# Rebuilding the spectral mixing stage of a Fourier block: swapped operands of the mixing products, quarter-width results, weights in the activation buffer, results scattered inside the chip

**Trace summary.** How to read it: one execution, slowest core, us unless ns; L and a number is a source line. 1 busy time by engine, 2 the same in 40 slices (tenths; PEclk the granted TensorE clock), 3 DMA queues, 4 the chain that set the end, 5 groups by cost and what they waited for, 6 DMA issues and landing times. The chain is left out here.

```text
span 1272.6 us, 22506 instructions
## 1 busy us (share of the span) xinstructions
PE 1114.9 (88%) x7072; PEld 905.8 (71%) x7072; DVE 879.9 (69%) x2183; ACT 665.2 (52%) x1299; POOL 347.9 (27%) x351
## 2 busy tenths in 40 slices
PE   2634799999754899999989999999999889999998
PEld 1224788888522788888876776767767668889997
DVE  6626465555437788887776877969969867766665
ACT  2421334344133565666667757756664346676555
POOL 4564011001008200000013743734716621111110
PEclk9665677878567899999999999999999879999999
DMA  8653999996172000000010000000000000001001
GB/s 245 146 133 76 178 174 201 198 182 122 31 202 65 1 1 0 0 0 0 0 44 1 1 1 1 1 1 1 1 1 1 1 1 25 25 26 36 25 25 37
DMA packets 153073, 70.22 MB, mean 55 GB/s; under 512 B 117968, under 2 KB 145392, under 8 KB 153008
## 3 DMA queue, kind: packets, MB, share of 16 engines
q1 hardware_dynamic: 129208, 47.38, 18.2%
q10 hardware_dynamic: 19232, 9.18, 3.8%
q0 software_dynamic: 4576, 12.93, 3.5%
HBM read 43.91 MB, written 18.87 MB: 49 GB/s over the span
## 5 line engine op out<-in xcount | busy, mean ns | idle before, releaser
L1129 PE MATMUL L_conv_ps<-w2hl,L_conv_hhi 128*128 128x384 f32 x768 | 229.0, 366 | 1.3 <-DVE X L1025 1.3
L939 ACT ACTIVATE L_conv_hf<-L_conv_ps,L_conv_b 128x512 f32<-128x512 f32 x192 | 132.1, 688 | 175.0 <-PE L_conv_ps L1110 170.2
L1129 PE MATMUL L_conv_ps<-w2hl,L_conv_hlo 128*128 128x192 f32 x768 | 188.6, 252 | 0.0
L1015 DVE TENSOR_TENSOR L_conv_hlo<-L_conv_hf,L_conv_hhi 128x512 fp32r<-128x512 f32 x192 | 129.4, 688 | 84.5 <-ACT L_conv_hhi L948 81.5
L1521 PE MATMUL sc_ps<-sc_hi,wh 128*128 128x512 f32 (+1 forms) x440 | 161.0, 438 | 3.4 <-ACT sc_prod L1303 3.2
L1129 PEld LDWEIGHTS L_conv_ps<-w2hl,L_conv_hhi 128*128 128x128 f32 x768 | 144.7, 188 | 4.6 <-DVE X L1025 2.1
L1521 PE MATMUL sc_ps<-sc_hi,wl 128*128 128x512 f32 (+1 forms) x440 | 147.8, 392 | 0.0
L1129 PEld LDWEIGHTS L_conv_ps<-w2hl,L_conv_hlo 128*128 128x128 f32 x768 | 146.6, 191 | 0.0
L449 ACT ACTIVATE cross<-psF 32x192 f32<-32x192 f32 x136 | 43.8, 322 | 175.1 <-PE psF L667 165.9
L1376 DVE TENSOR_TENSOR sc_prod<-sc_ps,sc_gate 128x512 f32<-128x512 f32 x168 | 110.2, 680 | 15.1 <-PE sc_ps L1521 15.1
L948 ACT ACTIVATE L_conv_hhi<-L_conv_hf 128x512 fp32r<-128x512 f32 x192 | 116.3, 622 | 0.0
(11 more groups left out here) (139 smaller groups left out, 2313.8 us busy)
## 6 DMA issues: line engine op xcount, KB each, us to landing
row_bufs<-in_L_conv_w SPq DMA_DIRECT2D x16, 576.0 KB
Wt<-in_L_conv_w SPq DMA_DIRECT2D x14, 576.0 KB
X<-in_x POOLq DMA_DIRECT2D x8, 768.0 KB, 6.0
rows_spectrum<-row_bufs SPq DMA_DIRECT2D x32, 192.0 KB, 3.3
d<-rows_spectrum SPq DMA_DIRECT2D x8, 768.0 KB, 4.9
S<-xh ACTq DMA_DIRECT2D x64, 96.0 KB
rows_mixed<-d POOLq DMA_DIRECT2D x32, 192.0 KB, 5.9
d<-rows_mixed SPq DMA_DIRECT2D x8, 768.0 KB, 8.5
```

Of the source, the lines that this page charges most:

```text
L939: nc.scalar.activation(hf[:, m % 3, :], ps[:, RB + m % 2, :], gelu, bias=b1[:, m:m + 1]).then_inc(act1, 1)
L1015: nc.vector.tensor_tensor(hlo[:, m, :], hf[:, m % 3, :], hhi[:, m, :].bitcast(F32), ALU.subtract).then_inc(h_lo, 1)
L1129: mm = pe.matmul(o, x, w, start=(m == 0 and n == 0), stop=(m == MT - 1 and n == 1), skip_group_check=True)
```

**Old kernel.**

| what | value |
|---|---|
| time, median of 3 runs | 1276.27 us (1276.23 to 1278.8) |
| the profiled execution: its time / its span | 1273.96 us / 1272.6 us |
| TensorE busy with products | 1114.9 us, 88% of the span |
| VectorE / ScalarE / GpSimd busy | 879.9 / 665.2 / 347.9 us |
| first row transforms, first mixing product, end of the mixing products | 15.9 us, 117.8 us, 341.9 us |
| start of `inverse_rows` / first transpose of the MLP | 366.0 us / 396.4 us |
| moved by DMA | 70.22 MB in 153073 packets, 117968 of them under 512 B |

**Task.**

```python
residual = x
xn = _layernorm(x, norm1_w, norm1_b)
xf = jnp.fft.rfft2(xn.astype(jnp.float32), axes=(1, 2), norm='ortho')
xf = xf.reshape(B, h, w // 2 + 1, NB, BS)
o1 = jnp.einsum('bhwni,hwnio->bhwno', xf, w1c) + b1c
o1 = jax.lax.complex(jax.nn.relu(o1.real), jax.nn.relu(o1.imag))
xs = jnp.fft.irfft2(o1.reshape(B, h, w // 2 + 1, C), s=(h, w), axes=(1, 2), norm='ortho')
xm = _layernorm(xs, norm2_w, norm2_b)
hdn = jax.nn.gelu(xm @ mlp_w1 + mlp_b1, approximate=False)
return xs + residual + hdn @ mlp_w2 + mlp_b2
```

**Change tried.**

- The mixing product is turned round: the mixing weights (24 columns, real or imaginary part apart) are loaded, and `S` (64 columns) is streamed. Real and imaginary parts are summed in PSUM by a second product, so that a unit has 128 products; their results lie in four groups of partitions, 0, 32, 64 and 96. There are 17 units, the odd frequency taking one full unit.
- `S` has three planes (negated imaginary, real, imaginary). VectorE and ScalarE write the last two from PSUM with a scale that is zero off the block (`spread`, 8 instructions each); GpSimd makes the negated plane from SBUF. The DMA that spread, ScalarE's cross copies, VectorE's sums and the separate ReLU go; ScalarE rectifies 128x512 pieces of PSUM, VectorE transposes.
- The mixing weights go into four ring buffers inside X, which is loaded again from DRAM at the end. Stores of the row spectrum and scatters of the mixed rows are written with contiguous rows; the latter go straight to `XS` in SBUF, in two portions per group, and the second DRAM array goes.
- The MLP bias is added to x in the MLP by GpSimd, no longer in the Fourier stage.

Most removed lines are left out below; they stand in the kernel above.

```diff
...
-        F1 = nc.dram_tensor("rows_spectrum", [W, H, B, C], F32, kind="Internal").ap()
-        F2 = nc.dram_tensor("rows_mixed", [B, H, W, C], F32, kind="Internal").ap()
+        F1 = nc.dram_tensor("rows_spectrum", [P, TPB, B * C], F32, kind="Internal").ap()
...
+        Wt = [X[0:HALF + NH, NT // RING * r:NT // RING * (r + 1), :].rearrange("p a c -> p (a c)").rearrange(
+            "p (k h o r) -> p k h o r", k=2, h=H, o=BS) for r in range(RING)]
+        spectrum = [sb("spectrum0", [P, 3 * NH * B * 2 * H]), sh.spectrum]
+        S = [spectrum[k][0:HALF + NH, :].rearrange("p (a n b f) -> p a n b f", a=3, n=NH, b=B) for k in range(2)]
...
+        units = [(0, 0), (0, 1), None] + [(g, s) for g in range(1, NG) for s in range(2)]
+        UNITS = len(units)
+        last_of = [2] + [2 * g + 2 for g in range(1, NG)]
...
+            for u in range(UNITS):
+                r = u % RING
+                if u >= RING:
+                    sp.wait_ge(mixed, 2 * (u - RING + 1))
+                for k in range(2):
+                    s, at = (k, WF - 1) if units[u] is None else (units[u][1], 2 * units[u][0] + k)
+                    into = Wt[r][:, k].rearrange("p h o r -> p h (o r)")
+                    sp.dma_start(into[0:HALF], w_v[s, at]).then_inc(w_in[r], 16)
+                    sp.dma_start(into[HALF:HALF + NH], b_v[s, at]).then_inc(w_in[r], 16)
...
+            def again(u):
+                r = u % RING
+                for k in (2 * r, 2 * r + 1):
+                    sp.dma_start(X[:, B * k:B * (k + 1), :], x_v[k]).then_inc(sh.x_back[r], 16)
+            for u in range(UNITS - RING, UNITS):
+                sp.wait_ge(mixed, 2 * (u + 1))
+                if u == UNITS - 2:
+                    for dst, src in sh.mlp_loads("L0_conv_"):
+                        sp.dma_start(dst, src).then_inc(sh.raw_in, 16)
+                again(u)
...
+                pool.dma_start(F1[:, k, :], d1[k % 2].rearrange("p b c -> p (b c)")).then_inc(f1_out[k % 2], 16)
...
+            def negate(u):
+                pool.wait_ge(spread_v, spread_by["v"][u])
+                pool.wait_ge(spread_a, spread_by["a"][u])
+                nc.gpsimd.tensor_scalar(S[u % 2][0:HALF, 0], S[u % 2][0:HALF, 2], -1.0, None, ALU.mult).then_inc(negated, 1)
+            def scatter(g, half):
+                if half == 0:
+                    pool.wait_ge(d3_v, 2 * (g + 1))
+                    pool.wait_ge(d3_a, 2 * (g + 1))
+                for k in range(TPB // 2 * half, TPB // 2 * (half + 1)):
+                    pool.dma_start(XS[g:P:NG, B * k:B * (k + 1), :].rearrange("p b c -> p (b c)"),
+                                   d3[g % 2][k:P:TPB, :]).then_inc(sh.rows_in[g % 2][k], 16)
+            vectors = sh.vector_loads()
+            for u in range(UNITS):
+                negate(u)
+                sh.load_vectors(pool, vectors[4 * u:4 * (u + 1)])
+                for g in range(NG):
+                    if u in (last_of[g] + 4, last_of[g] + 5):
+                        scatter(g, u - last_of[g] - 4)
...
+            def rectify(u):
+                if u >= 2:
+                    act.wait_ge(turned, u - 1)
+                for q in range(2):
+                    act.wait_ge(mixed, 2 * u + q + 1)
+                    nc.scalar.activation(
+                        Y[u % 2][:, :, :, 8 * q:8 * q + 8].rearrange("p m r h -> p h r m"),
+                        ps[:, 2 * (u % 2) + q, :].rearrange("p (h r m) -> p h r m", h=8, r=2), ACT.Relu).then_inc(relu, 1)
+            def inverse_out(g, half):
+                j = 2 * half + 1
+                act.wait_ge(inv_done, 4 * g + j + 1)
+                if g >= 2 and half == 0:
+                    for k in range(TPB):
+                        act.wait_ge(sh.rows_in[g % 2][k], 16 * (g // 2))
+                nc.scalar.activation(d3[g % 2][:, 384 * j:384 * j + 384], ps[:, 7, 0:384], ACT.Copy).then_inc(d3_a, 1)
...
+            def spread(u):
+                dve.wait_ge(hdft, u + 1)
+                if u >= 2:
+                    dve.wait_ge(mixed, 2 * (u - 1))
+                v = ps[0:HALF, col_bank(u), :].rearrange("p (b r f) -> p r b f", b=B // 2, r=2)
+                for cut, of in slots(u):
+                    for part, n in itertools.product((2, 1), range(NH)):
+                        scale = gm[:, of, n:n + 1]
+                        nc.vector.tensor_scalar(S[u % 2][0:HALF, part, n, 0:B // 2, cut], v[:, int(part != 1), :, cut], scale,
+                                                None, ALU.mult).then_inc(spread_v, 1)
+                if u < 2:
+                    dve.wait_ge(spread_v, spread_by["v"][u] - NH)
+                    dve.wait_ge(spread_a, spread_by["a"][u])
+                    for n in range(NH):
+                        nc.vector.tensor_scalar(S[u][0:HALF, 1, n, :, 0], S[u][0:HALF, 1, n, :, 0], dc[:, u, n:n + 1],
+                                                None, ALU.add).then_inc(spread_v, 1)
+            def turn(u):
+                dve.wait_ge(relu, 2 * (u + 1))
+                if units[u] is None:
+                    into = Zn[:, :, :, :]
+                else:
+                    g, s = units[u]
+                    passed(dve, inv_done, 4 * (g - 1))
+                    into = Z[g % 2][:, :, s, :, :]
+                nc.vector.transpose(into.rearrange("p b n o -> p n b o"),
+                                    Y[u % 2][:, :, :, :].rearrange("p m r h -> p m (r h)")).then_inc(turned, 1)
...
+            def columns(u):
+                g = 0 if units[u] is None else units[u][0]
+                pe.wait_ge(d2_in[g % 2], 16 * (g // 2 + 1))
+                if u >= 2:
+                    spread_done(0 if u == 2 else u - 1)
+                at = col_bank(u)
+                for b in range(B):
+                    bank, col = at + b // 4, P * (b % 4)
+                    if units[u] is None:
+                        for s in range(2):
+                            out = ps[0:HALF, bank, col:col + P].rearrange("p (r f) -> p r f", r=2)[:, :, H * s:H * (s + 1)]
+                            mm = pe.matmul(out, d2[0][:, b, HALF * s:HALF * (s + 1)], fwd_h0[:, P:], start=True, stop=True)
                     else:
+                        s = units[u][1]
+                        mm = pe.matmul(ps[0:HALF, bank, col:col + P], d2[g % 2][:, b, HALF * s:HALF * (s + 1)],
+                                       fwd_h0[:, 0:P] if g == 0 else fwd_h[:, :], start=True, stop=True)
+                mm.then_inc(hdft, 1)
...
+            def products(u):
+                r = u % RING
+                pe.wait_ge(w_in[r], 64 * (u // RING + 1))
+                spread_done(u)
+                if u == 0:
                     pe.wait_ge(ones_in, 32)
+                for hl in range(H // 2):
+                    q, col = hl // 8, 2 * NH * B * (hl % 8)
+                    if hl % 8 == 0 and u >= 2:
+                        pe.wait_ge(relu, 2 * (u - 2) + q + 1)
+                    for part in range(2):
+                        for j in range(4):
+                            k, h = j // 2, H // 2 * (j % 2) + hl
+                            mm = pe.matmul(ps[H * j:H * j + BS, 2 * (u % 2) + q, col:col + 2 * NH * B],
+                                           Wt[r][:, k, h, :, part],
+                                           S[u % 2][:, 1 - part:3 - part, :, :, k * H + h].rearrange("p a n b -> p (a n b)"),
+                                           start=(part == 0), stop=(part == 1), skip_group_check=True)
+                    if hl % 8 == 7:
+                        mm.then_inc(mixed, 1)
...
+            columns(0)
+            columns(1)
+            for u in range(UNITS):
+                products(u)
+                if u + 2 < UNITS:
+                    columns(u + 2)
+                for g in range(NG):
+                    if u == last_of[g] + 1:
+                        inverse(g, 0)
+                    elif u == last_of[g] + 2:
+                        inverse(g, 1)
...
-                if XS is None:
-                    for k in range(GT):
-                        nc.gpsimd.tensor_tensor(X[:, GT * i + k, :], X[:, GT * i + k, :], b2[:, :],
-                                                ALU.add).then_inc(biased, 1)
-                else:
+                for k in range(GT):
+                    nc.gpsimd.tensor_tensor(X[:, GT * i + k, :], X[:, GT * i + k, :], b2[:, :],
+                                            ALU.add).then_inc(biased if XS is None else based, 1)
+                if XS is not None:
+                    pool.wait_ge(based, GT * (i + 1))
                     tiles = bass.ds(GT * i, GT)
                     nc.gpsimd.tensor_tensor(X[:, tiles, :], X[:, tiles, :], XS[:, tiles, :], ALU.add).then_inc(biased, GT)
+            if XS is not None:
+                for back in sh.x_back:
+                    pool.wait_ge(back, 2 * 16)
...
```

More of the change, by code:

```diff
@@ L51, in dft_tables, with order @@
     eye = np.eye(HH)
-    fwd_w, inv_w = np.kron(eye, fw), np.kron(eye, iw)
+    def order(shape, axes):
```

(275 more changed lines are left out.)

375 lines of the change are left out of this document (126 added, 249 removed).

**After the run.** The edit saved 2.7% of the run time.

The kernel after takes 1241.55 us (1237.6 to 1245.14, 4 runs), against 1276.25 us: a ratio of 0.9726 with a 95% interval of 0.969 to 0.9762. The forecast was 1264 us.

A forecast was written before the change was run, and what follows sets the result against it. The prediction took the order of TensorE's program to bound the stage of mixing products. Its terms, -3 (units) -10 (start) -4 (tail) +5 (MLP), summed to about -12 us, giving 1264 us with a range from 1222 to 1345.

The forecast's parts named there:

- the whole start of the stage: Fourier stage before the first mixing product: without GpSimd's bias pass that product should come some 10 us sooner.
- The price of the products: Mixing products on TensorE: 24 loaded columns instead of 64 give an estimated 29 ns a pair, 7.4 us a unit.
- may overlap: Mixing products: each streams 64 columns into a quarter of the array, so neighbours may run at once; no separate size given.
- the pace does not follow the granted clock: Old mixing products: a load-and-multiply pair takes 57.5 ns at an average granted clock of 0.87 and at 0.50.
- The rival, that a pair keeps 57.5 ns whatever it loads: Mixing products: 256 pairs take 14.7 us, a unit 19.2 us, the time about 1365 us; no chance of its own.
- The rival of half the clock: New mixing stage: a granted clock of half throughout puts the time near 1310 us; no chance of its own.
- The tail without the second DRAM trip: End of the Fourier stage: dropping the second DRAM trip saves about 4 us.
- The MLP: Start of the MLP: VectorE works slower beside GpSimd's added work, costing about 5 us.
- The units: Mixing stage: 17 units of 13 us, 221 us instead of 224 us for 18 units, a term of -3 us.

**Why the time fell by three times what was forecast.**

**The main cause lies ahead of the mixing products, not in them.** The change takes GpSimd's pass of 64 bias additions out of the Fourier stage. In the kernel before, one VectorE addition of 8 elements per partition, which TensorE and the first product waited for, stood from 91.8 to 110.5 us until that pass ended. With this pass alone moved into the MLP the addition took 0.23 us, the first product came 18.3 us earlier, and the kernel took 1256.99 us against 1273.98: 17.0 of the 34.7 us. The prediction had seen that the pass goes, but gave 10 us to the whole start of the stage, where 23.9 us were gained (first product at 94.0 instead of 117.8 us). This is the term that was mis-sized. A row of the profile had the price: two additions of 8 elements with a mean of 9490 ns, one of them the 18.75 us.

The Trainium skill, page "SBUF — State Buffer", section "Who interferes with whom", says that VectorE in a two-port mode and GpSimd share a pair of ports, and that the second to come is blocked for the whole instruction of the first. The trace agrees that VectorE is blocked by GpSimd, and that the PSUM-reading operations beside it (0.44 us each) are not; whether the addition ran in such a mode, no run shows. But it was blocked for some 34 GpSimd instructions in a row (64 of them take 35.55 us), not for one, and here the measurement decides.

**The second part of the start was not in the forecast at all.** ScalarE issued the first mixing weights from its own queue in the middle of the row transforms, and stood 13.1 and 6.7 us behind it. With these loads moved to SyncE's queue alone, the first transform along the height came 10.1 us earlier and the time fell by 5.8 us (ratio 0.9923 to 0.9967). The change issues them from SyncE too; its own first transform came 6.4 us earlier, with more weights loaded beside the rows. The two moves tried alone give 17.0 and 5.8 us; that the rest of the 34.7 us comes from the new stage and its tail is read from the two profiles.

**The price of the products came out as forecast, but not for the reason given; that is partly luck.** The claim was that a pair of load and product costs 57.5 ns because it loads 64 columns, that 24 columns would bring it to about 29 ns, and that a unit would take 13 us. It took 28.9 ns, and 217.4 us for 17 units, 12.8 us each. But the narrower load did not shorten a product. In the old kernel, whose neighbouring products use the two halves of the array, two product instructions start together every 112 ns; in the new one, which uses four quarters, four start together every 112 ns. The gain is four side by side instead of two. Where the products run one at a time, the price is the same for both: 112 ns a pair in the old kernel's last group (64 columns loaded, all in one half) and 111 ns in the new kernel with all products put into one quarter (24 columns loaded). That kernel took 1553.9 us: without the four quarters the change would have been a loss of nearly 280 us. The text had said only that neighbours in different quarters "may overlap".

What sets the 112 ns stays open. With 32 instead of 64 columns of `S` loaded in the old kernel a pair took 30.5 ns, and 59.3 ns where one runs at a time. So the price went with the columns of `S` that a product takes in, whether they are loaded or streamed (64: 111 to 112 ns, 32: 59 ns). In both kernels neighbouring columns of `S` lie 256 bytes apart. Whether their number or this spacing counts was not tried.

The Trainium skill, page "TensorE: Matmul & The Clock Gate", section "LDWEIGHTS (loading the stationary operand)", puts a load at its number of columns divided by 1.2, in ns. By that rule, 64 columns are an estimate of 53 ns, 32 columns of 27 ns and 24 columns of 20 ns. The first two lie within some 4 ns of a pair in two halves (57.5 and 30.5 ns), the third does not fit the 28.9 ns in four quarters, and none fits products that run one at a time (112, 59.3 and 111 ns). The measurement decides: no run here shows that the load sets the pace.

The forecast also read that the pace does not follow the granted clock. That holds, but not in the stretch it named for a clock of 0.50: the products there are those of the last group, at 112 ns a pair. In full units rounds of two start 111 ns apart both at 0.50 (119.9 to 125.0 us) and at 1.00 (129.5 to 132.8 us).

The rival, that a pair keeps 57.5 ns whatever it loads, fell with the two pairs of 28.9 and 30.5 ns. (It was put at about 1365 us; its own terms add up to 1369.) One product at a time, though, does keep its price when 24 instead of 64 columns are loaded. The rival of half the clock fell too: the granted clock was 0.84 to 0.90 in stretches of the new stage, higher than the 0.65 to 0.78 of the old one.

**The freed DMA may have been a condition; that is not shown.** With 32 of 64 columns loaded the old kernel's products took half as long, but it gained only 12 us and then waited mostly for DMA (32.3 us for the row spectrum, 12.1 us for the spread operand). The old stage moved 36.6 MB at a DMA share above 1.0 in its steady part; the new one moves 31.5 MB, at 0.69 to 0.88. That this room was needed for the new pace was not tried by itself.

**The small terms.** The tail without the second DRAM trip was put at -4 us and gave -5.3 to the MLP's first transpose. The MLP was put at +5 us for GpSimd's added work, and gave +1.4, from two parts. VectorE's first eight normalisations took 5.44 us instead of 13.70; before, an unbroken row of GpSimd's long additions (1.8 us each) stood beside all of them, after, they alternate with short ones. So the fourth transpose comes 6.4 us closer to the first, where the forecast had VectorE slower. Later VectorE is slower beside GpSimd, in the way that was forecast: its 192 subtractions of 128x512 take 141.0 us instead of 129.4. The units gave -6.6 instead of -3. That the last three terms come from the parts named is read from the traces and was not tried alone.

**What to carry to other kernels.**

Look for an instruction that takes far longer than its size allows (8 elements in 18.75 us) and ask which engine was at work beside it, above all in the short chain ahead of a long pipeline, where nothing hides it. Where small products follow each other, read from their starts in the trace how many run side by side. Load the operand that fits into a quarter of the 128 columns, and spread the results over the four quarters of the output partitions: here that doubled the pace, and the narrower load did not shorten a product. Keep DMA issues out of the queue of an engine whose work a pipeline waits for.

**What the runs showed of the hardware that was not expected.**

- VectorE's SBUF-to-SBUF addition waited not for one GpSimd instruction but for the end of an unbroken run of them: 18.75 us and 18.50 us in two kernels, 0.23 us without the run. GpSimd's memsets do the same: with the first weight loads moved, a VectorE operation of 128x8 elements in the row stage (L491) took 7.09 us, to 32.37 us, where GpSimd's memsets end at 32.34; alone it takes 0.17 us.
- Float32 products, 100 rows deep, run side by side almost fully: with 24 columns loaded and 64 streamed, 28.9 ns a pair in four quarters and 111 ns in one; with 64 loaded and 48 streamed, 57.5 ns in two halves and 112 ns in one. One round took 110 to 112 ns in all four cases, in the old kernel at a granted clock of 0.50 as well as of 1.00.
- At 29 ns a pair TensorE stops 12 times in the 4352 pairs of the mixing products, for 0.5 to 3.3 us, with nothing to wait for ("issue"), 25.3 us in all. Often there are 254 pairs from one stop to the next, those of other products counted in. The kernel after shows it here (40, 16 and 198 pairs):

```profile
113.22 1.29 PE L640 MATMUL psF<-spectrum,X 100*24 100x64 f32 x40 [2.80 <-issue]
114.44 3.12 PE L623 MATMUL psF<-fwd_h,d 128*96 128x128 f32 x16
117.49 5.79 PE L640 MATMUL psF<-spectrum,X 100*24 100x64 f32 x198
124.94 1.95 PE L640 MATMUL psF<-spectrum,X 100*24 100x64 f32 x58 [1.65 <-issue]
```

  With all products in one quarter, at 111 ns a pair, the same program has no such stops. The DMA queue marked "instruction" moved 35 packets in this stage, against 14 before. This points to the loading of code that is written out without a loop; it was not tried.
